# First ternary weights beside the last head, output projection behind gate and up, down projection by weight chunks over eight banks

**Profiler page.** How to read it: one execution, slowest core, us unless ns; L and a number is a source line. 1 busy time by engine, 2 the same in 40 slices (tenths; PEclk the granted TensorE clock), 3 DMA queues, 4 the chain that set the end, 5 groups by cost and what they waited for, 6 DMA issues and landing times.

```text
span 3205.7 us, 49291 instructions; the slowest of 8 cores (3180.5 to 3205.7 us)
## 1 busy us (share of the span) xinstructions
PE 2606.5 (81%) x13192; PEld 1215.2 (38%) x13192; DVE 1570.1 (49%) x2317; ACT 1419.5 (44%) x2365; POOL 384.3 (12%) x668
## 2 busy tenths in 40 slices
PE   4999797899999999999937799989988512268889
PEld 2454343344444444444413344434433201123334
DVE  4662435365666556656513166666666333322221
ACT  1221444455555555555522044444444364445550
POOL 0000000032323233333210000000000000000000
PEclk9999898999999999999968899999999755579999
DMA  6555776555555555555455367767775354478875
GB/s 168 177 165 135 217 220 211 174 150 159 153 152 150 156 153 152 151 155 153 131 161 140 109 211 237 233 235 228 234 239 191 116 175 149 156 237 277 290 273 182
DMA packets 173443, 589.42 MB, mean 184 GB/s; under 512 B 17920, under 2 KB 55168, under 8 KB 145280
## 3 DMA queue, kind: packets, MB, share of 16 engines
q1 hardware_dynamic: 151296, 431.06, 43.7%
q0 software_dynamic: 21888, 155.20, 16.0%
HBM read 534.81 MB, written 68.16 MB: 188 GB/s over the span
## 4 chain that ended last, share of the span: by engine, by line
PE 49%; DMA 19%; DVE 12%; ACT 10%; issue 6%; POOL 3%; SPq 1%; DVEq 0%; ACTq 0%; POOLq 0%
PE j_ps L713 11%; PE v_ps L682 9%; DMA xob<-xown 5%; PE o_ps L757 4%; PE gps L820 4%; PE s_ps L735 4%; DMA wfp<-gwt_r 4%; PE z_ps L759 4%; DMA hgr<-hgscr 4%; PE j_ps L716 4%; ACT sgn L1292 3%; ACT sgn L1294 3%; PE ups L826 3%; PE wops L801 3%; POOL s L591 3%
## 5 line engine op out<-in xcount | busy, mean ns | idle before, releaser
L1274 ACT ACTIVATE s<-s_ps,rk 128x512 bf16<-128x512 f32 (+3 forms) x768 | 438.4, 579 | 347.2 <-PE s_ps L735 341.2
L713 PE MATMUL j_ps<-xnT,wkf 128*128 128x512 bf16 x2048 | 553.8, 379 | 1.1 <-ACT vst L1208 1.1
L682 PE MATMUL v_ps<-wvb,xnT 128*128 128x512 bf16 x2048 | 461.2, 386 | 15.7 <-ACT lnst L1196 7.1
L591 POOL TENSOR_TENSOR s<-s,maskb 128x128 bf16<-128x128 bf16 x512 | 303.4, 596 | 1026.7 <-ACT s L1274 1023.1
L820 PE MATMUL gps<-terng,xqs 128*128 128x512 bf16 x1408 | 341.4, 399 | 75.2 <-DVE ternu L1077 57.1
L857 PE MATMUL dps<-dtern,hqts 128*128 128x512 bf16 x1408 | 323.7, 393 | 58.9 <-DMA hqts<-hqtd 56.4
L826 PE MATMUL ups<-ternu,xqs 128*128 128x512 bf16 x1408 | 318.3, 379 | 0.0
L682 PEld LDWEIGHTS v_ps<-wvb,xnT 128*128 128x128 bf16 x2048 | 201.6, 99 | 258.4 <-issue 33.9
L757 PE MATMUL o_ps<-s,vt 128*128 128x512 bf16 (+3 forms) x768 | 249.5, 325 | 34.1 <-POOL s L591 32.5
L713 PEld LDWEIGHTS j_ps<-xnT,wkf 128*128 128x128 bf16 x2048 | 195.7, 97 | 183.4 <-issue 1.6
L735 PE MATMUL s_ps<-qT,kT 128*128 128x512 bf16 (+3 forms) x768 | 249.6, 325 | 8.3 <-ACT s L1274 1.7
(11 more groups left out here) (126 smaller groups left out, 2870.2 us busy)
## 6 DMA issues: line engine op xcount, KB each, us to landing
wfp<-gwt_r SPq DMA_DIRECT2D x176, 512.0 KB, 4.6
wfpt<-gwt_r POOLq DMA_DIRECT2D x88, 1024.0 KB, 6.4
wfp<-dwt_r SPq DMA_DIRECT2D x88, 512.0 KB, 4.4
xqs<-xqsc SPq DMA_DIRECT2D x88, 512.0 KB, 4.8
wfpt<-dwt_r POOLq DMA_DIRECT2D x44, 1024.0 KB, 7.3
hqts<-hqtd SPq DMA_DIRECT2D x32, 1408.0 KB, 8.7
xf<-xfull SPq DMA_DIRECT2D x32, 1024.0 KB, 7.1
hgscr<-hgb SPq DMA_DIRECT2D x88, 256.0 KB, 2.6
```

The costliest lines, as they stand in the source:

```text
L591: at["mask", u] = pool.did(po.tensor_tensor(s2[u % 4][:, 0:128], s2[u % 4][:, 0:128], maskb[:, slot * 128:(slot + 1) * 128], ALU.mult))
L682: ins = te.matmul(v_ps[i % 4][:], xv[:, j, f, s * 128:(s + 1) * 128], wvb[m % 2][:, f * 512:(f + 1) * 512], start=(f == 0), stop=(f == 15))
L713: ins = te.matmul(j_ps[c % 2][:], wkf[h % 2][:, f * 128:(f + 1) * 128], xv[:, j, f, :], start=(f == 0), stop=(f == 15))
L1274: at["s_read", x] = did(sc.activation(s2[u % 4][:, 0:w], s_ps[x % 2][:, 0:w], ACT.Square, scale=rk[:, c + slot:c + slot + 1]))
```

**Timings so far.**

| measured | value |
|---|---|
| median of 3 timed runs | 3243.86 us (3228.87 to 3439.56) |
| profiled execution, its own time | 3207.44 us |
| its span, slowest core | 3205.7 us |
| TensorE matmuls busy | 2606.5 us, 81% |
| VectorE, ScalarE, GpSimd busy | 1570.1, 1419.5, 384.3 us |
| mean granted TensorE clock | 0.913 of full speed |
| DMA | 589.42 MB, 184 GB/s |
| chain that ended last, by engine | PE 49%, DMA 19%, DVE 12%, ACT 10% |

**Computes.**

```python
def activation_quant(x):
    scale = 127.0 / clip(max(abs(x), axis=-1), 1e-05)
    return clip(round(x * scale), -128, 127) / scale
def weight_quant(w):
    scale = 1.0 / clip(mean(abs(w)), 1e-05)
    return clip(round(w * scale), -1, 1) / scale
def bit_linear(x, w, g):
    xn = rms_norm(x, g)
    return activation_quant(xn) @ weight_quant(w).T

xn = layernorm(x)
q, k = feature_map(xn @ Wq.T), feature_map(xn @ Wk.T)       # per head
a = where(causal, (q @ k.T / sqrt(128)) ** 2, 0)
attn = (a @ (xn @ Wv.T)) / (sum(a) + EPS) @ Wo.T
gate, up = split(bit_linear(xn, gate_w, gate_norm_w))
ffn = bit_linear(silu(gate) * up, down_w, down_norm_w)
out = x + attn + ffn
```

**Change tried.** The barriers behind the last head go. The sums of absolute weights end with head 13, one matmul with a matrix of ones adds them over the partitions during head 14, and in head 15 the eight chunk pairs of the first column group are made, one to a block; the quantised tokens (xqT, all 8 tiles) and dnw_s are loaded there too. Gate and up follow at once, and wait for single chunks. One pair for the next group is made in most steps; the up chunk takes two VectorE instructions in place of three. The output projection runs behind gate and up; the rounding of h is done between its tiles, three chunks to a tile, as a ScalarE multiply-add in place, a VectorE subtraction and four transposes, into one SBUF tile hqT. The projected tiles go to DRAM. Down goes by weight chunks: each chunk of 128x1024 is used for all 8 token tiles, which have a PSUM bank each, and the even and odd chunks are made on ScalarE and VectorE in turn. The core of the diff (removed lines and lines of set-up are left out):

```diff
--- before
+++ after
...
+    PAIRS_AT = {}
+    for g in range(NPAIR - 1):
+        for s, some in enumerate(((0, 1), (2,), (3,), (4,), (5,), (6,), (7,), ())):
+            PAIRS_AT[g * NOWN + s] = [8 * (g + 1) + i for i in some]
+    PAIRS_AT.update({(NPAIR - 1) * NOWN + s: [] for s in range(NOWN)})
+    NCH = NPAIR * NOWN
+    CH_AT = {it: [c for c in range(NCH) if 2 + c // 3 == it] for it in range(4 * NOWN + 1)}
+    NDT = 4 * (NFI // 2)
...
@@ -504,68 +478,91 @@
                 store_o(h - 1, 1)
             if j == 4:
                 store_o(h, 0)
...
+            for a in ([ABS_V[n]] if n in ABS_V else []) + ([ABS_S[n]] if n in ABS_S else []):
                 if a + 2 < len(abs_src):
                     load_abs(a + 2)
+            if n == 15 * NG + 2:
+                sp.wait_ge(pe.h, at["job", JOB["k", 15 * NG + 3, 0]])
+                for s in range(NOWN):
+                    at["xq"] = s_xq.did(sp.dma_start(out=xqT[:, s * DM:(s + 1) * DM], in_=xqsc[s]), 16)
+            if n == 15 * NG + 4:
+                sp.wait_ge(pe.h, at["job", JOB["k", 15 * NG + 5, 0]])
+                at["dnw"] = s_dnw.did(sp.dma_start(out=dnw_s[:], in_=dnwin), 16)
         store_o(H - 1, 1)
+        def store_h(it):
+            g, s = divmod(it, NOWN)
+            sp.wait_ge(dve.h, at["hg", it])
+            at["hgw", it] = s_hgw[it % 4].did(sp.dma_start(
+                out=hgscr[s][:, g * 512:(g + 1) * 512], in_=hgb[it % 4][:]), 16)
...
+        sp.wait_ge(pe.h, at["p2_mm"])
+        sp.wait_ge(act.h, at["act_p2"])
         at["osb"] = s_osb.did(sp.dma_start(
             out=O_sb.ap().rearrange("p (h c) -> p h c", h=H), in_=osc.rearrange("h p c -> p h c")), 16)
...
+        for it in range(NCH):
+            store_h(it)
...
+        def load_h(c):
+            jc, s = divmod(c, NOWN)
+            if c >= 6:
+                sp.wait_ge(dve.h, at["hq", c - 6])
+            at["hgr", c] = s_hgr[c % 6].did(sp.dma_start(
+                out=hgr[c % 6][:], in_=hgscr[s][:, jc * 512:(jc + 1) * 512]), 16)
+        def store_a(it):
+            m, s = divmod(it, NOWN)
+            if it % 2:
+                sp.wait_ge(dve.h, at["wo_out", it])
+            else:
+                sp.wait_ge(act.h, at["wo_out", it])
+            at["aw", it] = s_aw[it % 2].did(sp.dma_start(
+                out=asc[s][:, m * 512:(m + 1) * 512], in_=atb[it % 2][:]), 16)
+        sp.wait_ge(dve.h, at["hmax", NCH - 1])
+        for c in range(6):
+            load_h(c)
+        for it in range(4 * NOWN):
+            for c in CH_AT[it + 1]:
+                if c + 6 < NCH:
+                    load_h(c + 6)
+            if it:
+                store_a(it - 1)
+        store_a(4 * NOWN - 1)
         for k in range(2):
...
+            sp.wait_ge(s_aw[k].h, s_aw[k].n)
+        sp.wait_ge(pe.h, at["wo_mm", 4 * NOWN - 1])
+        def load_addends(m):
+            for s in range(NOWN):
+                if m:
+                    sp.wait_ge(dve.h, at["xa_free", m - 1, s])
+                s_xo[m % 2].did(sp.dma_start(
+                    out=xob[s][:], in_=xown[s * 128:(s + 1) * 128, m * 512:(m + 1) * 512]), 16)
+                at["xo", m] = s_xo[m % 2].did(sp.dma_start(
...
+        def load_pair(p):
+            for u in range(2):
+                i = 2 * p + u
+                if i >= 4 and u == 0:
+                    po.wait_ge(act.h, at["tern_read", i - 4])
+                elif i >= 4:
+                    po.wait_ge(dve.h, at["tern_read", i - 4])
+                at["tern_in", i] = s_gw[i % 4].did(po.dma_start(
+                    out=wfp[i % 4][:], in_=gwt_r[:, i * 1024:(i + 1) * 1024]), 16)
...
+            if n == 14 * NG + 6 and x == LASTX[n]:
+                for k in range(2):
+                    po.wait_ge(dve.h, at["abs", ABS_V[14 * NG - 1]])
+                    po.wait_ge(act.h, at["act_abs"])
+                    load_pair(k)
+            if n >= 15 * NG and x == LASTX[n]:
+                load_pair(n - 15 * NG + 2)
+        for p in range(10, NPAIRS):
+            load_pair(p)
+        def load_wo(m):
+            if m < 2:
+                po.wait_ge(pe.h, at["up", (NPAIR - 1) * NOWN - 1])
+            else:
                 po.wait_ge(pe.h, at["wo_free", m - 2])
             at["wo", m] = s_wo[m % 2].did(
                 po.dma_start(out=wosb[m % 2][:], in_=wot_r[:, m * 8192:(m + 1) * 8192]), 16)
...
+        def load_down(q):
+            i = 2 * NPAIRS + q
+            if q % 2 == 0:
+                po.wait_ge(act.h, at["tern_read", i - 4])
+            else:
+                po.wait_ge(dve.h, at["tern_read", i - 4])
+            at["tern_in", i] = s_gw[i % 4].did(po.dma_start(
+                out=wfp[i % 4][:], in_=dwt_r[:, q * 1024:(q + 1) * 1024]), 16)
+        load_wo(0)
+        load_wo(1)
+        for q in range(4):
+            load_down(q)
+        load_wo(2)
+        load_wo(3)
+        for q in range(4, NDT):
+            load_down(q)
     def tensor_program(te):
...
+        te.wait_ge(s_xq.h, at["xq"])
+        te.wait_ge(act.h, at["s_read", len(SEQ) - 1])
+        te.wait_ge(dve.h, at["job_out", len(JOBS) - 1])
+        te.wait_ge(dve.h, at["O", H - 1, 0])
+        for it in range(NCH):
             g, s = divmod(it, NOWN)
...
+            b, r = it % 3, g % 2
             if it >= 3:
                 te.wait_ge(act.h, at["silu", it - 3])
             for f in range(16):
...
+                if s == 0 and f % 2 == 0:
+                    te.wait_ge(dve.h, at["tern", 8 * g + f // 2, 0])
+                ins = te.matmul(gps[b][:], xqT[:, s * DM + f * 128:s * DM + (f + 1) * 128],
+                                tern[r][0][:, f * 512:(f + 1) * 512], start=(f == 0), stop=(f == 15))
             at["gate", it] = pe.did(ins)
             if it >= 3:
                 te.wait_ge(dve.h, at["h", it - 3])
+            elif it == 2:
+                te.wait_ge(dve.h, at["O", H - 1, 1])
             for f in range(16):
...
+                if s == 0 and f % 2 == 0:
+                    te.wait_ge(dve.h, at["tern", 8 * g + f // 2, 1])
+                ins = te.matmul(ups[b][:], xqT[:, s * DM + f * 128:s * DM + (f + 1) * 128],
+                                tern[r][1][:, f * 512:(f + 1) * 512], start=(f == 0), stop=(f == 15))
             at["up", it] = pe.did(ins)
...
+        te.wait_ge(s_osb.h, at["osb"])
+        te.wait_ge(act.h, at["act_p2"])
         for it in range(4 * NOWN):
             m, s = divmod(it, NOWN)
...
             if s == 0:
...
+                te.wait_ge(s_wo[m % 2].h, at["wo", m])
+            if it >= 2 and it % 2 == 0:
+                te.wait_ge(act.h, at["wo_out", it - 2])
+            elif it >= 2:
+                te.wait_ge(dve.h, at["wo_out", it - 2])
+            for hc in range(16):
+                ins = te.matmul(wops[it % 2][:], O_sb[:, hc * 1024 + s * 128:hc * 1024 + (s + 1) * 128],
+                                wosb[m % 2][:, hc * 512:(hc + 1) * 512], start=(hc == 0), stop=(hc == 15))
+            at["wo_mm", it] = pe.did(ins)
+            if s == NOWN - 1:
+                at["wo_free", m] = pe.n
+            for c in CH_AT[it]:
+                te.wait_ge(dve.h, at["hq", c])
+                if c >= 4:
+                    te.wait_ge(dve.h, at["hqT", c - 4])
+                for k in range(4):
+                    ins = te.transpose(tp4[c % 4][:, k * 128:(k + 1) * 128], hqb[c % 4][:, k * 128:(k + 1) * 128], ident[:])
+                at["hq_mm", c] = pe.did(ins)
+        te.wait_ge(act.h, at["wo_out", 4 * NOWN - 2])
+        te.wait_ge(dve.h, at["wo_out", 4 * NOWN - 1])
+        te.wait_ge(act.h, at["silu", NCH - 1])
+        te.wait_ge(dve.h, at["h", NCH - 1])
+        for q in range(NDT):
+            m, f2 = divmod(q, NFI // 2)
+            te.wait_ge(dve.h, at["dtern", q])
+            for s in range(NOWN):
+                if q == 0 and s == 0:
+                    te.wait_ge(dve.h, at["hqT", NCH - 1])
+                elif f2 == 0 and m and s % 2 == 0:
+                    te.wait_ge(act.h, at["d_out", m - 1, s])
+                elif f2 == 0 and m:
+                    te.wait_ge(dve.h, at["d_out", m - 1, s])
+                for k in range(2):
+                    f = 2 * f2 + k
+                    ins = te.matmul(d_ps[s][:], hqT[:, s * INTER + f * 128:s * INTER + (f + 1) * 128],
+                                    dtern[q % 8][:, k * 512:(k + 1) * 512], start=(f == 0), stop=(f == NFI - 1))
+                if f2 == NFI // 2 - 1:
+                    at["d_mm", m, s] = pe.did(ins)
+            if f2 < NFI // 2 - 1:
+                at["down", q] = pe.did(ins)
+            else:
+                at["down", q] = pe.n
     def vector_program(v):
@@ -1018,6 +1024,44 @@
         for c in range(4):
             projected(c)
...
+        def gate_up_pair(p):
+            g, f2 = divmod(p, 8)
+            cols = slice(f2 * 1024, (f2 + 1) * 1024)
+            w = wfp[(2 * p + 1) % 4]
+            v.wait_ge(s_gw[(2 * p + 1) % 4].h, at["tern_in", 2 * p + 1])
```

(231 more changed lines are left out.)

400 lines of the change are left out of this document (62 added, 338 removed).

**Forecast.** Three stages behind the attention were taken to set the end: 15 + 615 + 190 + 320 = 1140 us in place of 1566, so the span falls from 3206 to 2780 us; about 1% more gives 2800 us, range 2725 to 2890 us.

**Effect.** Faster: a run takes 12.7% less time than it did.

| measured | before | after |
|---|---|---|
| median of the timed runs | 3236.36 us | 2880.57 us (2808.84 to 2970.32) |
| ratio | 1 | 0.8726, 95% interval 0.8594 to 0.8858 |
| span of the profiled execution, slowest core | 3205.7 us | 2807.1 us |
| TensorE matmuls busy | 2606.5 us | 2558.0 us |
| mean granted TensorE clock | 0.913 | 0.974 to 0.980 |

Three of the four timed executions after the change were disturbed (one die at a lower clock), so their median stands higher than the time that the ratio gives, about 2824 us (0.8726 x 3236).

A forecast was written before the change was run, and what follows sets the result against it.

The forecast's parts named there:

- 15 us of delay for the last head: Last attention head: loading weights, xq and dnw beside it, at 257 GB/s at most, delays it by 15 us.
- 615 us for gate and up: Gate and up: 176 groups of 16 matmuls at 3.45 us, 607 us; the weights keep up, so 615 us.
- 190 us for projection and rounding as one stage: Output projection with rounding: about 44 MB at 257 GB/s, 171 us; with start and low clock 190 us.
- 320 us for down: Down: 88 chunks of 16 matmuls, 304 us; with evictions and the last stores 320 us.
- One per cent: Whole kernel: timed runs lie about 1% above the span, so 2800 us for a span of 2780 us.
- The slower rival: Projection with rounding load-starved at half clock, gate and up 675 us, last head 60 us longer: about 3260 us; chance 0.02.

**Why the prediction was right, and which terms were off.**

The prediction was a span of 2780 us and a time of 2800 us, in a range of 2725 to 2890 us; the span is 2807 us and the median 2881 us (about 2824 us by the ratio). That the stages behind the attention would lose most of their idle time, and the direction, held. The sum had four terms: 15 us of delay for the last head, 615 us for gate and up, 190 us for projection and rounding as one stage, 320 us for down. They measured 45, 609, 161 and 356 us, errors of +30, -6, -29 and +36 us. That the span was missed by only 27 us is partly luck, since these errors partly cancel.

**Main cause of the outcome.** Behind the attention the kernel had stages one after the other in which TensorE stood still: 443 us of 1570 us, and 66 us of 1127 us after the change. The largest part is the stretch of gap, output projection and rounding, which fell from 508 us to 161 us. With the rounding put back behind the projection, and nothing else changed, the stretch took 227 us: 129 us of projection and 98 us of rounding. So of the 347 us some 208 us come from a cheaper rounding stage (306 us to 98 us), 73 us are the gap and slow start of the projection (202 us to 129 us; TensorE had waited 36.5 us for O and 20.4 us for its weights there), and 66 us are the interleaving. The 208 us have several causes that were not tried apart: six read buffers, no int8 tiles, no second store and load, and 18 chunks fewer of down's ternary weights. Of these the old stage made 22, on ScalarE and VectorE, and VectorE stood 54.7 us waiting for their Sign activations; the new stretch makes four.

Gate and up gave 81 us more. Before the change TensorE stood 57 us there in ten waits of up to 6.2 us for a whole ternary column group, and those waits are gone; its busy time fell by another 23 us, at a granted clock of 1.00 where it had been 0.96. No run put the waits for whole groups back alone.

**The clock is part of it, and the smaller part.** In the old rounding TensorE was granted 0.52, in the gap and projection 0.79, and its busy time behind the attention fell by 66 us (1127 to 1061 us) with nearly the same matmuls. The idle time fell by 377 us. With the rounding alone behind the projection the clock was 0.53 again, close to the lower of its two levels (1.2 of 2.4 GHz), with 49 us of matmuls in 98 us; between the tiles it was 0.95. That the clock of TensorE is set by how busy it has been recently is what the Trainium skill says in "TensorE: Matmul & The Clock Gate", section "What's actually happening"; these rows agree.

**Gate and up: right.** 615 us were forecast from 176 groups of 16 matmuls at 3.45 us; 609 us were measured. The same page of the Trainium skill, in section "Wait — 56ns, not 53.3ns?", gives 215.7 ns from one matmul of 512 columns to the next; the trace agrees, 3.45 us for 16.

**The step that failed: the start of gate and up.** The prediction charged 15 us, all for the loads of the last head, and left the rest of the attention as it was. Gate and up began 45 us later than the last attention matmul had ended before. The values stage became 20 us shorter, which was not forecast, and the attention 65 us longer. The change also moves sums of absolute weights out of the values stage and lets ScalarE make one beside nearly every key group; there ScalarE stood 43 us waiting for chunks, in front of the squares that TensorE needed. With the 48 sums beside the wide groups left out, that wait was 5 us, the attention 1057 us instead of 1108 us, and the median of the eight cores' spans 43 us lower. About 15 us over the old attention remain, the size of the term that was charged; with the first eight pairs of ternary chunks made behind the last head instead of beside it, the attention ended 17 us earlier. So the size charged for the last head fits; what the term lacked are the sums.

**The joint stage: mis-sized by 29 us.** 190 us were charged: 44 MB at 257 GB/s, 171 us, and the rest for a start and some time at a low clock. It took 161 us at 207 GB/s, which is 33 MB. About 8 MB of the projection's inputs (O, and two of the four 2 MB blocks of its weights) and 2 MB of down's weights had been loaded during gate and up. At 257 GB/s 33 MB would be 129 us, so the rate of the loads did not set the length, though the forecast let it. TensorE's own work is 138 us of it, at a clock of 0.95; another 16 us it waited for ScalarE, which waited for stores.

**Down: mis-sized the other way by 36 us.** 320 us were forecast from 304 us of matmuls; 356 us were measured. VectorE stood up to 19 us before it could add the projected tiles, because they are requested only when the results of the column group before are out, and it made no chunks meanwhile; TensorE waited 33.8 us for these. With the addition moved from chunk 4 to chunk 14 of the group, the matmuls of down took 304 to 305 us on every core, and down 315 us on the slowest, near the forecast.

**Pairs beside the last head.** With the first eight pairs of ternary chunks made behind the last head, the median of the eight cores' spans rose by 25 us and the slowest core's by 42 us; these pairs are a small part of the gain.

**The timed median.** One per cent was added to the forecast span for it. In a single execution nothing of that size shows: the profiled one took 2808.8 us for a span of 2807.1 us, and 3207.4 us for 3205.7 us before the change. The recorded median, 2880.6 us, lies 2.6% above the span and only 9 us inside the range.

**The slower rival.** The prediction's price for it, about 3260 us, is not the sum of its own terms: a joint stage of 464 us in place of 190, gate and up of 675 us in place of 615 and 60 us more for the last head add 394 us to 2780 us, which is a span of 3174 us and with one per cent a time of 3206 us.

**What to carry to other kernels.**

When stages stand behind each other with barriers, count each stage's idle TensorE time and ask whether its work has the same buffers free as a stage that keeps TensorE busy; but measure the chain by itself too, because here making it cheaper, in part by moving other work out of it, was worth three times what hiding it was (208 and 66 us). Work that is moved to another place is paid for there: give every moved instruction a row in the sum, with the engine it stops and who waits for that engine (the sums of absolute weights cost 43 us where they were put). An in-order engine that waits for a late load stops everything behind it, as VectorE did in down (67.9 us in four waits, and TensorE 33.8 us behind it), so a use is best placed as late as its result allows.

**What the runs showed of the hardware.**

A small store that was issued just behind a large load landed late. In the joint stage ScalarE stood 69.2 us in 13 waits for stores of a projected tile (128 KB each), while the stage moved 207 GB/s. Of the 32 stores 28 landed 1.8 to 6.2 us after their issue. The other four took 15.9, 11.0, 16.4 and 12.8 us: they were issued 1.3 to 8.8 us behind the two 2 MB loads of projection weights at 2324 and 2369 us, which themselves took 15.9 and 16.7 us to land. The two longest waits of ScalarE are for such stores, and 15.0 of the 16.0 us that TensorE lost to ScalarE there lie right behind them (ScalarE's, then TensorE's instruction after the wait, in brackets the wait in us):

```profile
2341.91 0.59 ACT L1340 CAST atb<-wops 128x512 bf16<-128x512 f32 x1 [13.97 <-DMA asc<-atb]
2386.83 0.59 ACT L1340 CAST atb<-wops 128x512 bf16<-128x512 f32 x1 [14.67 <-DMA asc<-atb]
...
2342.64 4.96 PE L827 MATMUL wops<-wosb,O_sb 128*128 128x512 bf16 x16 [5.72 <-ACT atb L1340]
2387.56 6.37 PE L827 MATMUL wops<-wosb,O_sb 128*128 128x512 bf16 x16 [9.27 <-ACT atb L1340]
```

With the rounding behind the projection, where the projection moved only 78 GB/s, the four stores issued behind these two loads took 11.3 to 14.5 us and the others at most 5.1 us. No run left the loads out or moved them.

Down differed by 24 us between cores with the early addends (326 to 350 us) and by under 2 us with the late ones, so a wait for a load also carries the differences between cores.
